# Messages, queries and keys of a graph layer made in one loop, with the keys' transfers on ScalarE's queue

**Profile.** How to read it: one execution, slowest core, us unless ns; L and a number is a source line. 1 busy time by engine, 2 the same in 40 slices (tenths; PEclk the granted TensorE clock), 3 DMA queues, 4 the chain that set the end, 5 groups by cost and what they waited for, 6 DMA issues and landing times. The chain is left out here.

```text
span 10062.4 us, 134558 instructions
## 1 busy us (share of the span) xinstructions
PE 5041.8 (50%) x26068; PEld 4125.2 (41%) x26069; DVE 6784.5 (67%) x15119; ACT 2751.3 (27%) x6185; POOL 5027.4 (50%) x5134
## 2 busy tenths in 40 slices
PE   0110145555658888464735455363444465444455
PEld 0110135545627666363324444253444354444444
DVE  9969946666736666675216666777777766777767
ACT  5413225555612222242201111231111142111133
POOL 0037767777757777100017777004777501777700
PEclk9555556666656767697955766695555597555578
DMA  0002222222336777371785565372344374444446
GB/s 13 0 18 50 50 52 51 51 51 51 50 52 204 206 204 203 98 246 44 216 238 155 155 155 148 105 221 68 99 100 100 74 221 136 100 101 101 101 144 195
DMA packets 1108549, 1163.95 MB, mean 116 GB/s; under 512 B 134742, under 2 KB 865663, under 8 KB 1108467
## 3 DMA queue, kind: packets, MB, share of 16 engines
q1 hardware_dynamic: 890579, 722.55, 23.8%
q0 software_dynamic: 187936, 413.32, 18.4%
q10 hardware_dynamic: 29952, 27.28, 0.9%
HBM read 775.30 MB, written 387.30 MB: 116 GB/s over the span
## 5 line engine op out<-in xcount | busy, mean ns | idle before, releaser
L1108 PE MATMUL psum<-sb_qt,sb_fw 128*128 x6688 | 1712.8, 431 | 1795.9 <-DVE sb_xt L994 1770.6
L999 POOL DMA_INDIRECT sb_xt<-scr_tab_xl,sb_xt x1664 | 1672.7, 1005 | 1628.7 <-DVE sb_xt L994 1140.0
L1108 PEld LDWEIGHTS psum<-sb_qt,sb_fw 128*128 128x128 f32 x6688 | 1457.3, 307 | 2029.4 <-issue 2029.3
L1157 ACT ACTIVATE sb_fw<-psum 128x512 f32<-128x512 bf16 x840 | 501.4, 597 | 3829.7 <-PE psum L1102 3826.7
L999 POOL DMA_INDIRECT sb_xt<-scr_tab_msg,sb_xt x832 | 800.9, 963 | 482.2 <-DVE sb_xt L994 228.9
L999 POOL DMA_INDIRECT sb_xt<-scr_tab_dst,sb_xt x880 | 846.1, 962 | 284.9 <-issue 260.0
L999 POOL DMA_INDIRECT sb_xt<-scr_tab_kv,sb_xt x832 | 815.6, 980 | 285.4 <-issue 225.2
L593 POOL DMA_INDIRECT sb_la<-in_edge_attr,sb_kept x672 | 705.7, 1050 | 284.1 <-issue 219.7
L986 DVE TENSOR_TENSOR sb_fw<-sb_iota,sb_dl 128x512 bf16<-128x512 bf16 x840 | 582.2, 693 | 78.4 <-issue 50.7
L1078 DVE TENSOR_TENSOR sb_fw<-sb_xt,psum 128x512 f32<-128x512 f32 x416 | 285.9, 687 | 464.1 <-DMA sb_xt<-scr_tab_xl,sb_xt 462.6
L1372 DVE TENSOR_TENSOR sb_xt<-sb_xt,sb_la 128x512 f32<-128x512 f32 x624 | 423.5, 691 | 254.5 <-DMA sb_xt<-scr_spill 158.6
(11 more groups left out here) (406 smaller groups left out, 11249.3 us busy)
## 6 DMA issues: line engine op xcount, KB each, us to landing
sb_xt<-scr_spill SPq DMA_DIRECT2D x832, 256.0 KB, 3.7
scr_spill<-sb_xt SPq DMA_DIRECT2D x624, 256.0 KB, 2.4
sb_tt<-scr_hot SPq DMA_DIRECT2D x832, 128.0 KB, 3.6
scr_spill<-sb_tt SPq DMA_DIRECT2D x208, 256.0 KB, 2.7
scr_tab_msg<-sb_fw SPq DMA_DIRECT2D x50, 1024.0 KB, 5.4
scr_tab_msg<-sb_fw SPq DMA_DIRECT2D x25, 2048.0 KB, 17.1
scr_attr<-sb_la SPq DMA_DIRECT2D x208, 128.0 KB, 1.8
sb_xt<-scr_attr ACTq DMA_DIRECT2D x208, 128.0 KB
```

Of the source, the lines that this page charges most:

```text
L999: pool.indirect_dma_start(out=ring[:, j, :], out_offset=None, in_=table, in_offset=bass.IndirectOffsetOnAxis(ap=idx[:, j:j + 1], axis=0))\
L1108: m = pe.matmul(qps(b)[:, j, 0:qw], OHT[:, b, j, :], qt[:, bass.ds(tiles[j], 1), :].rearrange("p a q -> p (a q)"), start=True, stop=True)
L1157: act.activation(OHT[:, b, :, :], turned(b), ACT.Copy).then_inc(s_ohc.sem, 1)
```

**Old kernel.**

| | before |
|---|---|
| time, median of 3 runs | 10040.26 us (10035.58 to 10048.66) |
| time of the profiled execution | 10064.2 us |
| its span in the trace | 10062.4 us |
| mean granted clock of TensorE | 0.652 |
| busy in the whole span: PE, DVE, ACT, POOL | 5041.8, 6784.5, 2751.3, 5027.4 us |
| DMA bytes in the whole span | 1163.95 MB |
| messages: 50 transfers of 1 MB, median from issue to landing | 5.4 us |
| keys: 25 transfers of 2 MB, median from issue to landing | 17.1 us |

**Reference program.**

```python
q = (x @ Wq_w + Wq_b)[dst]
Wk1, Wk2, Wk3 = jnp.split(Wk_w, 3, axis=0)
k_node = x @ Wk1
k_rel = h_rel @ Wk2
k_base = k_node[src] + k_rel[edge_type] + Wk_b
score_base = jnp.sum(q * k_base, axis=-1)
...
proj = jnp.einsum('nd,rdo->nro', x, W_r)
msg = proj[src, edge_type] * attn_mean[:, None]
out = jax.ops.segment_sum(msg, dst, num_segments=n_nodes) + bias
```

**Change tried.** The product for queries and keys moves into the message loop, behind the fourth of the eight blocks, and uses the tile that is already transposed. VectorE copies the queries and then the keys out of PSUM at the end of its turn; it waits, before it overwrites the one buffer of keys, until the transfer of the tile before has landed. ScalarE issues the keys' transfer at the end of its turn. SyncE issues only the messages' transfers, and waits for the transfer of a stage just before that stage is needed again, no longer for both at the end of a turn. The call of `project` goes.

```diff
+            s_st, s_key, s_kept, s_sent = [sem(f"pr_st{h}") for h in range(2)], sem("pr_key"), sem("pr_kept"), sem("pr_sent")
+            KEY = over(FW, 5500, [2, D])
+            qt = QT[:, 0:NT * LQ].rearrange("p (t q) -> p t q", q=LQ)
...
                             pe.matmul(PS[:, n % 2 + 2 * (n // 2 % 2), :], xT, WRF[:, n * 512:(n + 1) * 512],
                                       start=True, stop=True).then_inc(s_pe.sem, 1)
+                            if n == 3:
+                                pe.wait_ge(s_kept.sem, i + 1)
+                                pe.matmul(PS[:, 5, 0:LQ + D], xT, WCAT[:, 0:LQ + D], start=True, stop=False)
+                                pe.matmul(PS[:, 5, 0:LQ + D], ones[0:1, :], BIAS[:, 0:LQ + D], start=False, stop=True)\
+                                  .then_inc(s_key.sem, 1)
...
                             copy(stages[m][:, n % 4, :], PS[:, n % 2 + 2 * (n // 2 % 2), :]).then_inc(s_c[h].sem, 1)
+                        if h == 0:
+                            eng.wait_ge(s_key.sem, i + 1)
+                            copy(qt[:, bass.ds(i, 1), :], PS[:, 5:6, 0:LQ])
+                            eng.wait_ge(s_sent.sem, i * 16 + 16)
+                            copy(KEY[:, 0, :], PS[:, 5, LQ:LQ + D]).then_inc(s_kept.sem, 1)
+                        else:
+                            eng.wait_ge(s_kept.sem, i + 2)
+                            eng.dma_start(target[bass.ds(i, 1), :, :, D:2 * D].rearrange("t p r o -> (t p) r o"),
+                                          bc(KEY[:, 0, :], 1, TYPES)).then_inc(s_sent.sem, 16)
...
-                    sp.sem_inc(s_stored.sem, 2)
+                    def send(i, m):
+                        for h in range(2):
+                            sp.wait_ge(s_c[h].sem, i * 4 + (2 * m + 4))
+                        sp.dma_start(target[bass.ds(i, 1), :, m * 16:(m + 1) * 16, 0:D].rearrange("t p r o -> (t p) r o"),
+                                     stages[m].rearrange("p a (r o) -> p (a r) o", o=D)).then_inc(s_st[m].sem, 16)
+
+                    sp.sem_inc(s_stored.sem, 1)
+                    sp.sem_inc(s_st[1].sem, 16)
+                    sp.sem_inc(s_sent.sem, 16)
                     with sp.Fori(0, NT) as i:
-                        for m in range(2):
-                            for h in range(2):
-                                sp.wait_ge(s_c[h].sem, i * 4 + (2 * m + 4))
-                            sp.dma_start(target[bass.ds(i, 1), :, m * 16:(m + 1) * 16, 0:D].rearrange("t p r o -> (t p) r o"),
-                                         stages[m].rearrange("p a (r o) -> p (a r) o", o=D)).then_inc(s_st[m].sem, 16)
-                        for m in range(2):
-                            sp.wait_ge(s_st[m].sem, i * 16 + 16)
-                            sp.sem_inc(s_stored.sem, 1)
-
-            project("l2p", X, LQ + D, LQ, None, [(LQ, LQ + D, d_msg)])
+                        send(i, 0)
+                        sp.wait_ge(s_st[1].sem, i * 16 + 16)
+                        sp.sem_inc(s_stored.sem, 1)
+                        send(i, 1)
+                        sp.wait_ge(s_st[0].sem, i * 16 + 16)
+                        sp.sem_inc(s_stored.sem, 1)
+                    sp.wait_ge(s_st[1].sem, NT * 16 + 16)
+                    sp.wait_ge(s_sent.sem, NT * 16 + 16)
+
             scores("l2s", "rules", d_msg, 2 * D, LQ)
```

More of the change, by code:

```diff
@@ L2003, in layer2 @@
             s_t, s_tc, s_pe, s_c = sem("pr_t"), sem("pr_tc"), sem("pr_pe"), [sem(f"pr_c{h}") for h in range(2)]
-            s_st = [sem(f"pr_st{h}") for h in range(2)]
+            s_st, s_key, s_kept, s_sent = [sem(f"pr_st{h}") for h in range(2)], sem("pr_key"), sem("pr_kept"), sem("pr_sent")
+            KEY = over(FW, 5500, [2, D])
+            qt = QT[:, 0:NT * LQ].rearrange("p (t q) -> p t q", q=LQ)
             WRF = WR.rearrange("p r o -> p (r o)")
@@ L2038, in copies @@
                             copy(stages[m][:, n % 4, :], PS[:, n % 2 + 2 * (n // 2 % 2), :]).then_inc(s_c[h].sem, 1)
+                        if h == 0:
[7 more added lines that the diff above has]
+                                          bc(KEY[:, 0, :], 1, TYPES)).then_inc(s_sent.sem, 16)
                 @block.vector
                 def _(dve):
+                    dve.sem_inc(s_kept.sem, 1)
                     copies(dve, dve.tensor_copy, 0)
```

**Outcome.** New time over old: 0.9936, so faster.

| | before | after |
|---|---|---|
| time, median | 10042.04 us (10035.58 to 10056.51, 5 runs) | 9982.42 us (9972.85 to 9984.3, 5 runs) |
| after / before | | 0.9936, 95% interval 0.9925 to 0.9946 |
| span of the profiled execution | 10062.4 us | 9971.1 us |
| first node copy of the messages to first work of the scores | 4773.8 to 5218.0: 444.2 us | 4760.3 to 5143.9: 383.6 us |

The kernel is faster by 0.64%, some 60 us. The two profiled executions differ by 91.3 us, but only 60.6 us of that lie in the stage that was changed: 13.5 us lie ahead of the loop and 17 us behind it, in code that is the same. In five profiles the loop starts at 4752.5 to 4773.8 us. So the stage is measured from its own start to its own end, and its 60.6 us agree with the medians.

A forecast was written before the change was run, and what follows sets the result against it. DMA transfers bound the stage: 380 us plus 15 is 395 us for today's 443, gain 48; with the chain 410 us, gain 33. It took 38 us, between the two: kernel 10002 us, range 9982 to 10040 us.

The forecast's parts named there:

- the keys' transfers fill the DMA engines' idle time of the messages: Message and key loops: no byte goes, the keys' transfers use the DMA engines' 53 us idle in the message loop.
- the coupling of the loop and the transfers: Merged loop: loop and transfers together come to about 15.8 us a tile, against 15.2 us for transfers alone.
- a chain near 15 us: One merged tile's sequence of key issue, transpose copy, products and copies: 11 us, near 15 with first four products at low clock.
- The floor: Merged stage: 190 + 190 = 380 us of transfers plus about 15 us to start, drain and leave, 395 us.
- its own sum of 410 us: Merged stage: 25 x 15.8 + 15 = 410 us, a gain of 33 us; 38 us was taken.
- The way to a slower kernel: Merged loop: clock stays at 0.50, a tile takes 19.5 us, stage 500 us, kernel 10097 us; chance of slower 0.09.

**Why the prediction missed the size.**

**The cause, and the main cause of the result: it named the right one.** It said that the bytes stay and that the keys' transfers fill the DMA engines' idle time of the messages, with one start and one drain less. Measured, the two loops kept the DMA engines busy for 378 us of 444 us before and 376 us of 384 us after. The merged loop with SyncE's old waits, the keys still on ScalarE's queue, gave the whole gain (0.9931 of the time before, stage 384.5 us). With a quarter of the loop's bytes taken away, a tile fell from 14.83 to 11.27 us, by 0.24. Of the 67 us of idle time before, about 7 us lay at the change from one loop to the other and 52 us in the message loop. The kernel gained about 60 us, where the forecast took 38 us; that size is what missed.

**The mis-sized term: 0.6 us a tile for the coupling of the loop and the transfers, 15 us in all.** The prediction took 15.2 us a tile, the time of the transfers alone, and went up to 15.8 us, because ScalarE's next copy stands behind its issue of the keys, TensorE idles and then starts at the low clock, and a chain near 15 us would be as long as the transfers. The events are there: after 8.5 us of waiting, the first eight matmul records took 6.39 us, at a granted clock of 0.50 in their first 4.2 us, where after 1.67 us of waiting they took 3.70 us at 1.00. But that chain measured 13.0 us from issue to issue, not 15: the clock rose before the first four products were done (6.39 us in place of 7.4 us), and from the end of the last product to the next issue it took 0.5 us, not 1.5 us. And it cost nothing: when the keys are issued, the second half of the tile's messages, issued 3 us earlier, is in flight too, some 3 MB or about 11 us of transfers (an estimate, by the 3.56 us that 1 MB less a tile took away). The first half of the next tile's messages follows 8.5 us after the issue of the keys, before they are done, and the DMA share in between was 1.02. Over the steady 354 us it was 1.01, so the coupling term is 0, not 15 us. The step that failed is the surcharge on top of two times that overlap, 15 and 15.2 us, without asking how much work the DMA queues hold while the chain runs.

**The floor was a little high.** It was put at 380 us of transfers and 15 us of start, drain and leaving, 395 us in all. Measured were 376 us busy and 8 us idle, 383.6 us; of the 4 us in the first term, most is within the rounding of the shares that it was read from. The 190 us of the message loop, 0.78 of 243 us, had come out at 7.6 us for 2 MB; in the merged loop 2 MB take 7.4 us. The start is short: the first messages leave 8.4 us after the first node copy, ahead of the first keys at 12.9 us. In the 14.9 us behind the last issue of the keys the DMA engines are busy for 0.87 of the time. This is 11 us of the miss, and the coupling 15 us. The forecast had been set 5 us below its own sum of 410 us, a choice between two values and no finding, so its stage of 405 us was off by 21 us and not by 26 us.

**What the prediction didn't weigh: SyncE's later waits.** The change also lets SyncE wait for a stage's transfer only just before that stage is needed. With this alone, and the two loops left apart, the message loop fell from 244 to 212 us and the kernel to 0.9964 of its time. They would have been half of the gain if the loops had stayed apart. In the merged loop they are worth nothing (stage 384.5 us without and 383.6 us with them), so this omission didn't move the sum.

**The way to a slower kernel did not come about.** The clock was to stay at 0.50 and a tile to take 19.5 us; the granted clock over the stage was 0.83, and 0.96 in the steady part of a loop that sends half of the keys. The Trainium skill, "TensorE: Matmul & The Clock Gate", Part 1, has the clock gate set by how busy TensorE has lately been; the low clock after 8.5 us of waiting and the full one after 1.67 us agree with that.

**ScalarE's queue is not needed.** With the same loop and the keys issued by SyncE, the kernel took 0.9932 of the time before and a tile 14.81 us. The Trainium skill, "DMA: Bandwidth & Descriptors", in the section "Issuing engines are not separate DMA queues", says that transfers issued by several engines run on the same 16 DMA engines and interleave, and that issuing from several saves only the issuing time. This run agrees: the same time to 0.02 us a tile, and an issue of messages held SyncE for 2.2 us at the median in place of 0.37 us.

**What to carry to other kernels.**

When two stages write much to HBM one after the other and one of them leaves the DMA engines partly idle, multiply each stage's DMA share by its length: the sum is a floor for the merged stage, and here the stage came within 1% of it (380 us forecast, 383.6 us measured, 8 us of them idle). It holds only while no other engine has more work; TensorE had 246 us. Add a surcharge for a chain only where the time from one issue to the next, of any transfer, is longer than what is then in flight: here 8.5 us against about 11 us, though the whole chain took 13.0 us. Two changes that fill the same idle time don't add up, so test each alone before giving either the credit.

**What the runs showed of the hardware.**

- Writes of 512 bytes to alternate halves of 1 KB rows, with the DMA share near 1, ran at 286 GB/s for the keys alone, at 283 GB/s for both halves in one loop, from two queues or from one, and at 277 GB/s with half of the keys.
- An issue behind other work on the same queue can hold the issuing engine: 7.0 us at the median for 2 MB behind others of 2 MB, but 0.55 us with no other keys in flight on its queue, although another queue's transfers were. That didn't make ScalarE free: its issue stands behind a wait for the key copy, which waits for the transfer before, and ScalarE sat idle for up to 9.2 us ahead of its copy of the transposed tile:

```profile
5116.84 0.29 DVE L2050 COPY sb_fw<-psum 128x128 f32<-128x128 f32 x1 [7.75 <-DMA scr_tab_msg<-sb_fw]
5117.31 0.55 ACTq L2053 DMA_DIRECT2D scr_tab_msg<-sb_fw  x1
5118.19 0.28 ACT L2063 ACTIVATE sb_fw<-psum 128x128 f32<-128x128 f32 x1 [9.20 <-issue]
```

- The part of the trace ahead of the loop, the same code in these kernels, ended between 4752.5 and 4773.8 us in five profiles. So a difference of 20 us between two single executions says nothing; the stage's own length was 381.1, 383.6 and 384.5 us in the three merged kernels with all bytes, 3.4 us apart.
